# A four-layer graph network on one core: one ScalarE table for logarithm and exponential, loaded by name twice

## The diff under test

```diff
+LN_AND_EXP = 6
...
+    def load_tables(self, act, which):
+
+        self.n += 1
+        act.add_instruction(mybir.InstLoadActFuncSet(name=f"I-{10 ** 6 + self.n}", engine=mybir.EngineType.Activation,
+                                                     act_func_set_id=which, ins=[], outs=[]))
...
             @block.scalar
             def _(act):
+                k.load_tables(act, LN_AND_EXP)
                 act.wait_ge(small_in, 80)
                 nc.scalar.activation(k.s(SIG), k.s(SIG), ACT.Exp, scale=-2.0)
                 nc.scalar.activation(k.s(GATE), k.s(GATE), ACT.Exp, scale=-1.0)
...
                     if before_close(s, 1):
                         sim.take_hi(act, 0, R - 1, True)
+                k.load_tables(act, LN_AND_EXP)
                 pipeline(act, NG, 1, 2, step, ahead=1)
```

## The program it belongs to

```python
def _ada_gcn(xn, weight, bias):                       # layers 0 and 3
    N, B, L = xn.shape
    x_norm = xn / jnp.maximum(jnp.linalg.norm(xn, axis=-1, keepdims=True), 1e-12)
    mean_sim = jnp.einsum('nbl,mbl->nm', x_norm, x_norm) / B
    ...                                               # top-k mask, degrees, two products
# layer 2
sigma = jnp.exp(log_sigma)
A_g = jnp.exp(-d2 / (2.0 * sigma * sigma)) * not_eye
w_l = jax.nn.sigmoid(gate_logit)
# the four layers
x = _layernorm(x + _L0_gnn_ref(x, adj, L0_gnn_bias), axis=-1)
x = _layernorm(x + _L1_gnn_ref(x, adj, adj, L1_gnn_bias), axis=-1)
x = _layernorm(x + _L2_gnn_ref(x, adj, ...), axis=-1)
x = _layernorm(x + _L3_gnn_ref(x, adj, L3_gnn_bias), axis=-1)
```

## Where the time went without the edit

| what | before |
|---|---|
| median of three runs | 1365.82 us (1363.73 to 1367.28) |
| span of the profiled execution | 1363.6 us |
| TensorE busy | 1300.4 us (95%) |
| VectorE busy | 1051.1 us (77%) |
| ScalarE busy | 816.4 us (60%) |
| GpSimd busy | 475.5 us (35%) |

### Profiler output for the unedited kernel

One profiled execution on the slowest core, in us unless ns is written; L12 is line 12 of the kernel. 1 busy time (PEld: TensorE's weight loads), 2 busy tenths in 40 slices (PEclk: granted clock), 3 DMA queues, 4 the chain that ended last, 5 costly groups with the idle time before them and its releaser, 6 DMA issues. The chain is left out here.

```text
span 1363.6 us, 28821 instructions
## 1 busy us (share of the span) xinstructions
PE 1300.4 (95%) x8832; PEld 725.7 (53%) x8832; DVE 1051.1 (77%) x2153; ACT 816.4 (60%) x1352; POOL 475.5 (35%) x798
## 2 busy tenths in 40 slices
PE   6899979999999999999999999999988987999998
PEld 2355655555555455555555555555545556455554
DVE  0598788888888868888888888888789877356665
ACT  4844636777777734555555555555534646677776
POOL 3200116777777711222222222222211010344443
PEclk9999979999999999999999999999999997999999
DMA  9776100200000012222222222222234420222222
GB/s 332 272 231 228 60 1 1 32 0 0 0 0 0 1 32 40 40 40 40 39 38 38 38 40 42 41 38 39 40 122 139 161 86 1 78 86 80 82 77 92
DMA packets 122911, 93.68 MB, mean 69 GB/s; under 512 B 87648, under 2 KB 87776, under 8 KB 122848
## 3 DMA queue, kind: packets, MB, share of 16 engines
q1 hardware_dynamic: 122720, 92.76, 23.7%
q0 software_dynamic: 128, 0.13, 0.0%
HBM read 54.86 MB, written 17.04 MB: 53 GB/s over the span
## 5 line engine op out<-in xcount | busy, mean ns | idle before, releaser
L2324 POOL TENSOR_TENSOR sq_lo<-sq,sq_hi 128x512 f16<-128x512 f32 x56 | 64.8, 1158 | 132.2 <-ACT sq_hi L1974 132.2
L480 PE MATMUL work<-tg_l,tg_h 128*128 128x512 f16 x256 | 90.6, 389 | 9.6 <-DVE tg_l L451 4.0
L1205 PE MATMUL work<-an_h,xwh 128*128 128x512 f16 x256 | 97.1, 379 | 2.5 <-DVE an_l L1088 2.1
L1956 PE MATMUL work<-m_h,xT 128*128 128x512 f16 x256 | 97.0, 379 | 0.0
L1957 PE MATMUL work<-m_l,xT 128*128 128x512 f16 x256 | 97.0, 379 | 0.0
L1958 PE MATMUL work<-m_h,xT 128*128 128x512 f16 x256 | 97.0, 379 | 0.0
L1206 PE MATMUL work<-an_l,xwh 128*128 128x512 f16 x256 | 97.0, 379 | 0.0
L1207 PE MATMUL work<-an_h,xwl 128*128 128x512 f16 x256 | 97.0, 379 | 0.0
L480 PE MATMUL work<-unit_lo,unit_hi 128*128 128x512 f16 x256 | 87.5, 379 | 3.9 <-DVE unit_lo L451 3.0
L1159 POOL TENSOR_TENSOR x_all<-x_all,t 128x512 f32 (+1 forms) x64 | 81.3, 1270 | 11.7 <-ACT t L1041 6.2
L1027 ACT ACTIVATE yh<-x_all,rstd 128x512 f16 (+1 forms) x64 | 46.2, 722 | 56.6 <-POOL rstd L1178 45.8
(11 more groups left out here) (506 smaller groups left out, 4441.0 us busy)
## 6 DMA issues: line engine op xcount, KB each, us to landing
x_all<-in_x_dram SPq DMA_DIRECT2D x16, 1024.0 KB, 14.2
tl<-rn_rows SPq DMA_DIRECT2D x64, 256.0 KB, 3.8
xT<-rn_rows SPq DMA_DIRECT2D x64, 256.0 KB, 3.7
out_dram<-x_all SPq DMA_DIRECT2D x64, 256.0 KB, 2.0
weights_a<-in_L_gnn_W_lang_dram SPq DMA_DIRECT2D x1, 1024.0 KB, 11.8
weights_a<-in_L_gnn_W_O_dram SPq DMA_DIRECT2D x4, 256.0 KB, 4.7
weights_b<-in_L_gnn_W_grav_dram SPq DMA_DIRECT2D x1, 1024.0 KB, 7.8
an_h<-in_L_gnn_W_V_dram SPq DMA_DIRECT2D x1, 512.0 KB, 6.1
```

The lines of the kernel that those rows point to most:

```text
L480: nc.tensor.matmul(pair[i][:], stat, lo[:, r, :], start=first, stop=False, skip_group_check=True)
L1205: nc.tensor.matmul(po[r][:], wh[:, r, cs], an_h[:, c, :], start=(c == 0), stop=False)
L1956: nc.tensor.matmul(work[j][:], xT_h[:, j, d, :], w["m_h"][:, d, :], start=(d == 0), stop=False)
L2324: pool.tensor_tensor(sq_lo[:, j, :], sq[:], sq_hi[:, j, :], ALU.subtract).then_inc(sq_l, 1)
```

## Forecast, written ahead of the run

TensorE, 95% busy, was taken as the bound, so most of the 10.3 us of ScalarE saved would be hidden; layer 0's early root gives about 2 us: 1365.82 - 2.0 = 1363.8 us, range 1360.9 to 1366.4.

## Measured

The edit hardly moved the run time (-0.18%).

The changed kernel takes 1362.33 us (median of 20 runs, 1359.63 to 1364.33), the kernel before, timed beside it, 1364.82 us (20 runs). The ratio is 0.9982, with a 95% interval of 0.9975 to 0.9989: 2.5 us faster, between 1.5 and 3.4 us.

What follows compares the result with a forecast made beforehand.

Steps and rivals of the forecast that it cites:

- Eight loads go, 10.3 us of ScalarE at most: All norm roots: their eight table loads of 1.283 us vanish, saving 10.3 us of ScalarE, an upper bound, mostly hidden.
- The early root of layer 0 carries about 2 us: Layer 0's early norm root: its two loads are exposed, so ScalarE's squares come 2.1 us earlier.
- the forecast sum of 0.8 and 1.28 us: Layer 0's early root: 0.8 us from the logarithm's late start plus 1.28 us for the exponential's load, together 2.1 us.
- Later work keeps the shift: After layer 0's early root: VectorE and TensorE limit later work, which keeps the shift; the end gains about 2 us.
- The early root of layer 3 is worth nothing: Layer 3's early root: used only after VectorE waited 3.60 us for TensorE; counted as nothing, hidden places together at most 1 us.
- The late roots are hidden: Late roots of layers 0 and 3: VectorE is the slower partner there; counted as nothing, hidden places together at most 1 us.
- The mixing stage's load is hidden: Mixing stage: its load falls where ScalarE has slack; counted as nothing, hidden places together at most 1 us.
- The other side: Broadcast loads collide with last input transfers, cancelling that gain, and the hand-placed load delays mixing by 1.3 us: 1367.1 us.

## Afterwards

### Why the prediction was right in its sum, and where a step missed

The kernel became 2.5 us faster (ratio 0.9982, interval 0.9975 to 0.9989); 2.0 us were forecast. The main cause is that four of the eight removed table loads stood at two places where TensorE was soon waiting for ScalarE, directly or through VectorE: the early norm root of layer 0 and the early norm root of layer 3. (A norm root is a logarithm and an exponential on ScalarE that turn squared norms into inverse norms; each of the two layers has an early one for the first part of the norms and a late one for the rest.) With two loads put back at each of these two places no gain could be measured (ratio to before 0.9999, interval 0.9990 to 1.0008; the medians still 1.0 us apart); with two loads put back at each of the late roots instead it stayed (0.9972, interval 0.9963 to 0.9982).

That the sum came so near is in part luck, as far as the traces go: the shift forecast for layer 0 was too large, layer 3's early root, taken as nothing, was not, and the two errors offset each other. The forecast range, 1360.9 to 1366.4 us, also held the case of no change.

**Eight loads go, 10.3 us of ScalarE at most.** Right: twelve loads became four, and ScalarE's busy time fell by 10.4 us. That only 2.5 us of it reached the end is the point of the case. The Trainium skill, "ScalarE: Activation LUTs", section "What ACT_TABLE_LOAD costs", gives 1283 ns for the load, which these traces show to the digit, and adds a drain of about 1380 ns at each switch, which they do not show: with the loads put back, a load starts at 40.33 us, the logarithm at 41.62, the next load at 42.27 and the exponential at 43.56 us. Here the measurement decides.

**The early root of layer 0 carries about 2 us.** The mechanism was right. From the copy of the squared norm, a ScalarE operation a few steps ahead of the root, to the squares behind the root ScalarE took 5.91 us before (38.76 to 44.67 us) and takes 3.80 us after (37.03 to 40.83 us): 2.11 us, which is the forecast sum of 0.8 and 1.28 us. With only the first load by name, which serves layer 0 alone, the time was 0.9981 of before (interval 0.9970 to 0.9992); with the loads put back at this root alone it was 0.9994 (0.9981 to 1.0007).

**Later work keeps the shift.** This step was too simple. The squares now run into the input transfers, for which ScalarE waits 8.9 us instead of 4.8 us. GpSimd stores the rows of inverse norms at 45.05 us instead of 50.38 us; but of these 5.3 us 1.7 us stood already at the copy of the squared norm, ahead of the root, and 1.5 us go with a fall of TensorE's granted clock to 0.52 from 46 to 49 us in that one profile of the kernel before. Counted from the copy, the store comes 2.1 us earlier without the two loads at this root (8.0 us in four profiles against 10.1 us in the three others with them): the whole shift. Over eight profiles, four with the loads and four without, the lead so counted is on average 2.0 us where the queue goes on with the rows, 1.5 us at the first unit vector, 1.3 us at the first high halves and 0.4 us at the square root that ends the stage. VectorE's further waits for those rows, loaded back over all partitions, in that stage grew from 3.8 to 5.2 us on average. Counted from the start of the span, the square root comes 1.7 us earlier (149.8 against 151.5 us); the profiles without the loads stood 1.2 us ahead already at the copy, and no run shows why. How much of the 2.1 us is left at the end of the stage thus stays open: between 0.4 and 1.7 us in the traces, while the timed runs allow the whole. What is left there is not lost again before layer 3: from this square root to the mixing stage's last exponential ahead of layer 3's early root it takes 819.4 to 819.9 us in all eight profiles.

**The early root of layer 3 is worth nothing.** This is the step that missed. The prediction looked at who uses the root, VectorE, which had indeed waited for TensorE first. It did not look at what ScalarE does next: three copies for the high halves of the gravity operand (layer 2's), which the two loads held back. VectorE's low halves follow them, and TensorE waited 0.66 us for those. Without the loads that wait is absent, and the stretch to the first value tile is 0.83 us shorter, 21.69 against 22.52 us, the same in four profiles of each kind. It stayed inside the 1 us that the forecast allowed for all such places together, and it offset, in part at least, the shift lost in layer 0. Behind this stretch the profiles scatter by 4.8 us with the granted clock, so they do not show how much of the 0.83 us reaches the end.

**The late roots are hidden.** Right, as the run with only their loads put back shows: VectorE works through the units of the next tiles meanwhile, without a gap. From the logarithm of layer 3's late root to the square root it takes 32.68, 30.71 and 31.13 us in three profiles with the loads and 31.34 to 31.50 us in five without: no cost that can be seen.

**The mixing stage's load is hidden.** Right. The automatic load stood at 502.41 us, ahead of the stage's first exponential; the load by name stands at 482.08 us, directly ahead of the stage's first copies, and delays them by its 1.28 us; but from the degrees' root of layer 0 to the first exponential of the mixing stage it takes 308.48 us before and 308.58 us after.

**The other side,** a collision of the broadcast loads with the last input transfers, is what the traces point to, in the small: from the queue's going on to the first unit vector it took 3.1 to 3.5 us in the four profiles with the loads at layer 0's early root and 3.2 to 4.3 us in the four without. In the changed kernel the DMA engines were 93% busy in that time (50.62 to 54.88 us), before the change 55% (54.60 to 57.75 us). It took a part of the lead, not all of it; no run separates it from other causes.

**A rival that no run separates** is TensorE's granted clock. It was 0.9867 on average in the 20 timed runs of the changed kernel and 0.9854 and 0.9857 in the 35 and 23 runs of the kernel before that list it, and within each kernel the runs with the lower clock are the longer ones. An estimate from the 148 timed runs that list their clock, with one level for each kernel and one common slope, gives 0.6 us for 0.001 of clock. At equal clock it leaves the kernel with loads back at both early roots 0.2 us below the one before (standard error 0.45 us), that with loads back at both late roots 2.7 us below, and the changed kernel 2.5 us below. By this estimate the clock does not carry the gain, but it moves single comparisons of this size by about 1 us.

### What to carry to other kernels

A removed instruction on an engine with slack is priced at each place where it stood, one by one: here 10.3 us of ScalarE gave 2.5 us, from four of eight places. Ask at each place not only who waits for the result, but what the same engine does next in its order and who waits for that. To share a table between a logarithm and the exponential behind it, count the loads in the trace: one set may hold both functions, as the Trainium skill, "ScalarE: Activation LUTs", section "Table sets: the hidden batching unit", says of `natural_log_exp_and_others`, and the placement may still alternate between two sets, as the eight loads of the kernel before show.

### What the runs showed of the hardware

A small store took 4.2 to 5.6 us to be seen by the queue that waits for it, and issuing it earlier cost the lead little. With the input transfers running (389 GB/s from 45.05 to 50.62 us in the changed kernel) the queue went on 5.55 to 5.57 us after the store's issue in the four profiles where the store came at 45.1 to 46.7 us, and 5.25 to 5.47 us after it in three where it came at 48.3 to 49.5 us. In the kernel before, with the store at 50.38 us and 154 GB/s up to 54.60 us, it took 4.22 us.

The stretch around layer 3's early root, at a granted clock of 1.00, repeats to a hundredth of a microsecond between executions and between kernels (22.52 and 21.69 us, four times each), while the start of the first stage moved by over 2 us (37.03 to 39.34 us) ahead of any changed instruction on the path, and the time behind layer 3's early root moved by 4.8 us with the granted clock (363.5 us at 0.98, 368.3 us at 0.96). A saving of 0.83 us is readable in such a stretch, though the timed total scatters by some microseconds.
